# Attention projection as one float32 product with whole weights, in place of two float32r passes over split weights

## What was changed

The weights are kept whole in one tensor, `wz`. `zed` makes one float32 matmul of them and the stacked features, in place of the two float32r matmuls, and then the same bias pass. `keep` and `self_keep` copy to float32 without the rounding. The preparation makes one copy in place of a rounded copy and a subtraction.

```diff
-        wz_hi = sb("wz_hi", [P, LAYERS, ZW])
-        wz_lo = sb("wz_lo", [P, LAYERS, ZW])
+        wz = sb("wz", [P, LAYERS, ZW])
...
                     out_z = z_ps(r)[:, e, :]
-                    rows = xt[:, r, e * P:(e + 1) * P].bitcast(F32R)
-                    pe.matmul(out_z, rows, wz_hi[:, bass.ds(l, 1), :].rearrange("p o z -> p (o z)").bitcast(F32R),
+                    pe.matmul(out_z, xt[:, r, e * P:(e + 1) * P], wz[:, bass.ds(l, 1), :].rearrange("p o z -> p (o z)"),
                               start=True, stop=False)
-                    pe.matmul(out_z, rows, wz_lo[:, bass.ds(l, 1), :].rearrange("p o z -> p (o z)").bitcast(F32R),
-                              start=False, stop=False)
                     last = pe.matmul(out_z, ones_b[:], bz[:, bass.ds(l, 1), :].rearrange("p o z -> p (o z)"),
                                      start=False, stop=True)
...
-                op.copy(xt[:, r, :].bitcast(F32R), xt_ps(r)[:, 0:PAIR]).then_inc(xt_done, 1)
+                op.copy(xt[:, r, :], xt_ps(r)[:, 0:PAIR]).then_inc(xt_done, 1)
...
-            seq(op.tensor_copy(wz_hi[:].bitcast(F32R), wz_raw))
-            seq(op.tensor_tensor(wz_lo[:].bitcast(F32R), wz_raw, wz_hi[:], ALU.subtract))
+            seq(op.tensor_copy(wz[:], wz_raw))
```

## What the kernel has to compute

```python
def gatv2_layer(x, Wl, bl, Wr, br, att, bias, src, dst, n):
    xl = (x @ Wl + bl).reshape(n, H, C)          # H = 8, C = 32
    xr = (x @ Wr + br).reshape(n, H, C)
    e = leaky_relu(xl[src] + xr[dst], NEG_SLOPE)
    logits = einsum('ehc,hc->eh', e, att)
    m = segment_max(logits, dst)
    p = exp(logits - m[dst])
    denom = segment_sum(p, dst)
    alpha = p / (denom[dst] + 1e-16)
    out = segment_sum(xl[src] * alpha[:, :, None], dst)
    return out.mean(axis=1) + bias
```

## Where the time went without the edit

| | us |
|---|---|
| median of 3 runs | 6655.68 (6652.39 to 6660.45) |
| profiled execution, its own time | 6658.41 |
| its span | 6656.6 |
| TensorE matmul busy | 5593.2 (84%) |
| TensorE weight loads busy | 4166.6 (63%) |
| VectorE busy | 5757.8 (86%) |
| ScalarE busy | 3339.6 (50%) |
| GpSimd busy | 4138.3 (62%) |

### Profiler output for the unedited kernel

The page is one execution under the profiler, slowest core; times in us unless marked ns, Lnnn a source line. Parts: engine busy times, 40 slices in busy tenths (PEclk is TensorE's granted clock), DMA queues, the critical chain, the costliest instruction groups (busy, mean ns, idle before and its releaser), DMA issues. The chain is left out here.

```text
span 6656.6 us, 154930 instructions
## 1 busy us (share of the span) xinstructions
PE 5593.2 (84%) x29320; PEld 4166.6 (63%) x29321; DVE 5757.8 (86%) x11545; ACT 3339.6 (50%) x10977; POOL 4138.3 (62%) x4714
## 2 busy tenths in 40 slices
PE   0589999897579998999658899998856999999998
PEld 0366666665456666666546666666555777777776
DVE  7689999998669999999758999999878888988988
ACT  0155666566136655666414566665723444444444
POOL 1576777771377776775147777776325777777775
PEclk8699999999589999999768999999968999999999
DMA  2433333331133333333023333333201111111111
GB/s 82 99 77 71 74 75 78 71 74 20 23 76 73 74 76 70 74 75 63 0 52 77 74 73 74 73 78 70 34 15 35 34 33 34 34 34 34 34 35 29
DMA packets 637497, 379.75 MB, mean 57 GB/s; under 512 B 496382, under 2 KB 574431, under 8 KB 637023
## 3 DMA queue, kind: packets, MB, share of 16 engines
q1 hardware_dynamic: 516702, 214.38, 13.4%
q0 software_dynamic: 120704, 164.41, 12.3%
HBM read 314.45 MB, written 18.02 MB: 50 GB/s over the span
## 5 line engine op out<-in xcount | busy, mean ns | idle before, releaser
L531 POOL DMA_INDIRECT xg<-table,idx x2808 | 2777.2, 989 | 1158.8 <-issue 719.0
L700 PE MATMUL psum<-px,oh 128*128 128x272 f32 x5616 | 1668.8, 421 | 85.9 <-DVE acc L1259 61.6
L684 PE MATMUL psum<-wz_hi,xt 128*128 x2964 | 1285.7, 434 | 50.9 <-ACT xt L954 49.7
L700 PEld LDWEIGHTS psum<-px,oh 128*128 128x128 f32 x5616 | 960.1, 190 | 519.6 <-DVE acc L1259 276.5
L1229 DVE SCALAR_TENSOR_TENSOR u<-psum,atts 128x512 f32<-128x512 f32 x1482 | 1015.2, 685 | 242.7 <-PE psum L688 221.4
L580 POOL DMA_INDIRECT xg<-table,idx x936 | 902.3, 964 | 395.3 <-issue 245.8
L1238 DVE TENSOR_REDUCE lg<-u 128x528 f32 (+1 forms) x1404 | 978.5, 697 | 129.6 <-issue 68.3
L883 ACT ACTIVATE dist<-iota_f,ndloc 128x128 f32<-128x128 f32 x2808 | 975.4, 394 | 45.0 <-PE psum L700 6.5
L1248 DVE TENSOR_TENSOR px<-xs,pg 128x528 f32 (+1 forms) x1404 | 980.5, 699 | 7.8 <-issue 7.8
L688 PE MATMUL psum<-bz,ones_b 96*128 x2964 | 885.5, 299 | 0.0
L894 ACT CAST xt<-psum 128x256 fp32r<-128x256 f32 x1404 | 518.3, 369 | 696.7 <-PE psum L688 406.1
(11 more groups left out here) (278 smaller groups left out, 7129.9 us busy)
## 6 DMA issues: line engine op xcount, KB each, us to landing
dr<-dlocs SPq DMA_DIRECT2D x468, 192.0 KB
xg<-table,idx POOLq DMA_INDIRECT x3744
xs<-xg SPq DMA_DIRECT2D x468, 96.0 KB
at<-w_rows SPq DMA_DIRECT2D x156, 192.0 KB
fl<-flags SPq DMA_DIRECT2D x30, 576.2 KB
flags<-fl SPq DMA_DIRECT2D x10, 576.2 KB, 3.2
table<-hn SPq DMA_DIRECT2D x3, 784.0 KB, 6.4
table<-gate SPq DMA_DIRECT2D x3, 784.0 KB, 10.6
```

Of the source, the lines that this page charges most:

```text
L531: nc.gpsimd.indirect_dma_start(out=xg[:, s % S6, t, 2 * C:5 * C], out_offset=None, in_=table, in_offset=bass.IndirectOffsetOnAxis(ap=idx[: ...
L684: pe.matmul(out_z, rows, wz_hi[:, bass.ds(l, 1), :].rearrange("p o z -> p (o z)").bitcast(F32R), start=True, stop=False)
L700: last = pe.matmul(agg_ps(r), oh[:, s % 3, e, :], px[:, s % 3, e, :], start=(e == 0), stop=(e == 1))
```

## Forecast, written ahead of the run

The prediction took TensorE, at 2.41 us a step against VectorE's 2.37, to bound the interleaved steps. It summed 6656 + 450 (steps) + 10 (own rows) - 10 (border slack) to about 7105 us, range 6960 to 7190 us.

## Measured

Change in run time: +6.1%.

The changed kernel takes 7063.67 us (median of 8 runs, 7061.0 to 7064.83) against 6655.9 us of the kernel before in the same measurement: 408 us more, a ratio of 1.0612 with a 95% interval of 1.06 to 1.0624.

The account below looks back on a forecast made before the run.

Parts of the forecast that it names:

- Size of the float32 product: Projection of each step: four float32 records of 0.222 us and two bias passes, 1.14 us, 0.39 us more than today's 0.75.
- The same number of weight loads, so nothing is won there: Projection: the old and new forms have equally many weight loads, so the change gains nothing from them.
- TensorE paces: Interleaved steps: TensorE at 2.41 us sets the pace over VectorE's 2.37 us, so a longer projection counts nearly in full.
- 1260 interleaved steps at 0.36 us, 450 us: Interleaved stretches: 3 x 420 steps each lengthen by 0.36 us, taken below the full 0.39 us, adding 450 us.
- The own rows, put at 10 us: Nodes' own rows: 78 more projections, only partly exposed because TensorE waits there for ScalarE's copy; some 10 us added.
- 10 us for slack at the borders of groups: Borders of groups: slack there absorbs some added time, so 10 us is subtracted from the total.
- The way to end faster, 6606 us: Projection: weight loads hold back float32r passes, float32 takes no longer, VectorE paces, 1260 steps win 50 us; chance faster 0.03.

## Afterwards

### Why the time came out at 7064 us and not at 7105 us

The main cause of the slowdown, 408 us, is the time for which the float32 product holds TensorE's array. For each 264-column tile the product takes two records of about 0.22 us where two float32r passes took 0.12 us each; the projection of a step grew from 0.75 to 1.13 us and the step of TensorE from 2.41 to 2.79 us. That array time alone is enough, without float32 or its weight loads, was shown by adding two bf16 passes to each tile of the kernel before: its step grew to 2.87 us, and it took 7155.3 us against 6647.4 us. The total of the prediction, 7105 us, was 41 us too high.

- Size of the float32 product: read from the message layer's float32 matmuls, 0.84 ns a column, as 1.14 us for a projection. It measured 1.13 us. The Trainium skill, FP8 and Floating Point Precision, section TensorE Precision Notes, says that true FP32 takes four passes through the array, while reduced-precision FP32 reads the four bytes and truncates. The trace comes near to that, with 0.44 us for a float32 tile beside 0.12 us for a float32r pass, a ratio of 3.7.
- "The same number of weight loads, so nothing is won there": right. There are 5928 loads for the product in both kernels.
- "TensorE paces" the kernel before: this step failed for the interleaved groups. The prediction read it from VectorE's 221.4 us of waiting for the projection over the whole span. Of these only 65.5 us lie in the 27 interleaved groups (16.7, 24.4 and 24.4 us in the three layers). The rest lies where a half of the step runs alone, as the 40.2 us between the first layer's normalisation and the end of the second layer's first group, and in the own rows, as the 11.9 us of the second layer. The prediction also compared steps (2.41 with 2.37 us) and not bodies: VectorE's first step of a body takes 2.8 us, which makes its body 14.65 us against TensorE's 14.46 us. With one float32r pass less for each tile the interleaved groups took 3626.1 us instead of 3623.0 us, and with half of the gathers left out of the kernel before VectorE's starts were still 2.37 us apart, with nothing to wait for. The error is small in its effect, 0.2 us in each of 210 bodies or 40 us, because the two engines were so close.
- 1260 interleaved steps at 0.36 us, 450 us: this is the term that was mis-sized. The interleaved groups grew by 373.1 us. What was left out is GpSimd: it needs about 16.2 us for the gathers of a body that VectorE and TensorE did in 14.65 us, so its lead ran out and steps waited for gathers. The changed body of 16.76 us is longer than what GpSimd needs for most of its own, and these waits are gone. With half of the gathers left out of both kernels the groups differ by 449.8 us, and the kernel before alone gains in them, by 75.8 us. So 77 us of the step cost were hidden behind a third engine. That 0.36 us a step then agrees with 449.8 us is luck: the prediction took it in place of 0.39 us for weight loads that would be exposed before and hidden after, while TensorE's own step grew by 0.38 us, and VectorE's body, 0.2 us longer than TensorE's before, took most of what is missing.
- The own rows, put at 10 us: they cost 31.4 us, 0.40 us for each of 78 projections, that is, all of it. The prediction took TensorE's wait there for ScalarE's copy as slack. It is the opposite: the copy, the projection, VectorE's product and ScalarE's next copy follow one another there, so every added pass stands in the chain. VectorE's timeline shows it, first of the kernel before, then of the kernel after:

```profile
3239.93 1.43 DVE L1229 SCALAR_TENSOR_TENSOR u<-psum,atts 128x512 f32<-128x512 f32 x2 [0.90 <-PE psum L688]
...
3243.48 1.43 DVE L1229 SCALAR_TENSOR_TENSOR u<-psum,atts 128x512 f32<-128x512 f32 x2 [0.90 <-PE psum L688]
```

```profile
3500.09 0.69 DVE L1224 SCALAR_TENSOR_TENSOR u<-psum,atts 128x512 f32<-128x512 f32 x1 [1.27 <-PE psum L684]
...
3504.40 0.69 DVE L1224 SCALAR_TENSOR_TENSOR u<-psum,atts 128x512 f32<-128x512 f32 x1 [1.27 <-PE psum L684]
```

  A pair of projections takes 4.31 us instead of 3.55 us.
- The prediction took off 10 us for slack at the borders of groups and nothing for the preparation: the beginning up to the first layer's second group changed by 0.7 us, and the first groups of layers 2 and 3 by 0.5 us together. The slack that existed was not at the borders but in the gathers.
- The way to end faster, 6606 us (the float32r passes held back by their weight loads, so that float32 records take no longer): it did not come. The float32r passes end 0.12 us apart although each has a load of 0.19 us in the records.

In sum: 373 + 31 us and a few us elsewhere, against 450 + 10 - 10. The misses, 77 us too much on one side and 21 and 10 us too little on the other, partly cancel.

### What to carry to other kernels

One float32 product is not cheaper than two float32r passes because it is one instruction: count the time in the array, 0.44 us here beside 0.12 us for a float32r pass over the same columns. Before an engine is called the pacer, compare whole bodies of the loop, borders included, and take the wait from the stretch in question, not from the page's total. And when a change slows the pacing engine, look for an engine that was even slower over the same body and lived on a lead, as GpSimd here: its waits go away, and with them a part of the price. The other way round, waits for such an engine grow when the pacing engines get less to do: with one float32r pass less for each tile TensorE waited 99.3 us for gathers in the interleaved groups instead of 48.0 us.

### What the runs showed of the hardware that was not expected

With one float32r pass less TensorE's granted clock fell early in the projections of the own rows. Windows of 10 and 20 us in the second layer's own rows, in the kernel with that pass left out (stretch, length, then busy us of TensorE, its weight loads, VectorE, ScalarE and GpSimd, the granted clock, and two columns for the DMA):

```profile
3233.00:3243.00 10.00, 5.64 (x43) 4.32 (x42) 7.75 (x13) 5.75 (x26) 0.00 (x0) 1.00 0.00 0
3243.00:3253.00 10.00, 6.14 (x33) 4.56 (x31) 7.38 (x12) 5.27 (x24) 0.00 (x0) 0.69 0.00 0
3253.00:3273.00 20.00, 15.42 (x62) 11.33 (x60) 13.00 (x20) 8.42 (x37) 0.00 (x0) 0.50 0.00 0
```

and in the kernel before:

```profile
3234.00:3244.00 10.00, 6.03 (x45) 4.99 (x46) 7.22 (x12) 5.25 (x23) 0.00 (x0) 1.00 0.00 0
3244.00:3264.00 20.00, 11.83 (x88) 9.41 (x87) 15.09 (x24) 10.32 (x46) 0.00 (x0) 1.00 0.00 0
```

The clock went from 1.00 to 0.50, from 2.4 to 1.2 GHz, after TensorE had been busy 5.64 of 10 us; the kernel before kept 1.00 with 6.03 of 10 us, and the changed kernel with 7.28. At the lower clock the two passes of a tile took 0.47 us, more than the three passes' 0.37 us at the full clock, and the own rows and their output took 446.1 us instead of 444.6 us, where the pass left out was expected to save 20 us. The fall came 19 to 22 us into the own rows in all three layers. In the other profiles it came only after the last of these projections, as at 3272.3 us in the kernel before. Whether it follows from the lighter load or only came with it, these runs do not settle.

The waits for gathers cost clock as well. In the kernel before TensorE waited 1.7 us for a gather until 2336.2 us in an interleaved group, and right after it the granted clock was 0.50:

```profile
2337.00:2340.40 3.40, 3.40 (x12) 2.68 (x12) 0.40 (x3) 0.04 (x1) 2.48 (x4) 0.50 0.17 39
```

VectorE was busy 0.40 us of these 3.40 us. Beside the falls between groups, while the maxima are found, which every kernel here has, the 27 interleaved groups of the kernel before have seven such falls, each within 1.6 us of the end of a wait for a gather of 1.4 to 2.1 us; with one float32r pass less there are 19, and in the changed kernel, as in both kernels with half of the gathers, there is none. So the price of a late gather is more than the wait for it, and that is a part of the 75.8 us that the kernel before gained without half of its gathers. The Trainium skill, TensorE: Matmul & The Clock Gate, section HAM oscillation, describes a kernel in which TensorE waits for DMA and the clock drops between its two levels; the trace agrees in the drop from 1.00 to 0.50 after such waits.

A float32 or float32r weight load of 128 x 128 took 0.19 us, a bf16 one of 96 x 128 took 0.10 us. The same page of the Trainium skill, section LDWEIGHTS (loading the stationary operand), puts a load at the number of its columns over 1.2 in ns; an estimate from that for 128 columns is 107 ns. The bf16 load agrees, the four-byte ones do not, and for those the trace decides.
